# Four-row partitions and column halves in the last stage of a spectral convolution

## What was changed

A partition of the output slot held one image row of eight channels, so a store went in runs of 128 floats (512 B). Now partition (c, x) of 4 x 32 holds rows 4x to 4x+3 of channels c and c+4, so that each store has two runs of 512 floats (2 KB) per partition. The table `hinv` is laid out anew for this, as 64 output columns for each of the four rows r. In `rows`, each of the six products of 128 x 512 becomes four products of 64 x 256: two for r, and two halves, of which each takes four of the eight channels and writes one half of the partitions of the bank. The two evictions write the places r = 0, 1 and r = 2, 3 in place of even and odd channels.

```diff
--- before.py
+++ after.py
@@ -41,6 +41,7 @@
 JB = P // KS
 KB = JB * KS
 NB = -(-P // JB)
+RO = 4
 
 
 def constants():
@@ -55,9 +56,10 @@
     fw = np.concatenate([cos, -sin, sin, cos], 1)
 
     hh = np.stack([cos[:, order], -sin[:, order]], 2).reshape(P, 2 * MODES).T
-    hinv = np.zeros((P, 2, P))
-    hinv[:2 * MODES, 0] = hh
-    hinv[2 * MODES:, 1] = hh
+    hinv = np.zeros((2, 2 * MODES, RO, 2, P // RO))
+    for a in range(2):
+        hinv[a, :, :, a] = hh.reshape(2 * MODES, P // RO, RO).transpose(0, 2, 1)
+    hinv = hinv.reshape(P, 2, P)
     mask = np.tile(np.eye(C), (KQ, 1))
 
     place = np.zeros((P, NB, P))
@@ -128,7 +130,7 @@
         mask = t32[:, 6 * MODES + P:]
         asis, turned = t16[:, 0:P], t16[:, P:2 * P]
         gw = [t16[:, 2 * P:3 * P], t16[:, 5 * P:6 * P]]
-        hinv = [[t16[:, (n + i) * P:(n + i + 1) * P] for n in (3, 6)] for i in range(2)]
+        hinv = [t16[:, n * P:(n + 2) * P].rearrange("p (r m) -> p r m", r=RO) for n in (3, 6)]
         kt = sb("kt", [KB, C, KS])
 
         modes = sb("modes", [P, G, NK, 2, KYC, 2, B], F16)
@@ -142,7 +144,8 @@
         wraw = wflat.rearrange("p (o r n) -> p o r n", o=C, r=2)
         wpairs = wall[:, 0:NCH * SLOT].bitcast(F16).rearrange("p (c t r n o) -> p c t r n o", c=NCH, t=2, r=2, o=CH)
         NS = 8
-        ob = wall[:, 0:NS * OCT * W].rearrange("p (k c w) -> p k c w", k=NS, c=OCT)
+        ob = wall[:, 0:NS * OCT * W].rearrange("p (k u r w) -> p k r u w", k=NS, u=2, r=RO)
+        obs = wall[:, 0:NS * OCT * W].rearrange("p (k u n) -> p k u n", k=NS, u=2)
         pcs = wall[:, NS * OCT * W:NS * OCT * W + 2 * 512].bitcast(F16).rearrange("p (k t n) -> p k t n", k=2, t=2)
         wmax = sb("wmax", [P, 1])
         wscale = sb("wscale", [P, 1])
@@ -318,7 +321,7 @@
             return x[b, t * OCT:(t + 1) * OCT].rearrange("c h w -> h c w")
 
         def out_oct(t):
-            return out.rearrange("b (t c) h w -> (b t) h c w", t=NOCT)[t]
+            return out.rearrange("b (t u c) (x r) w -> (b t) (c x) u (r w)", t=NOCT, u=2, r=RO)[t]
 
         def steps(eng, step):
 
@@ -466,7 +469,7 @@
             def add(t, k):
                 pool.wait_ge(s_oe, t + 1)
                 pool.wait_ge(s_oo, t + 1)
-                pool.dma_start(out_oct(t), ob[:, k, :, :], accum_op=ALU.add).then_inc(s_os[k], 16)
+                pool.dma_start(out_oct(t), obs[:, k, :, :], accum_op=ALU.add).then_inc(s_os[k], 16)
 
             with pool.Fori(0, B * NOCT // NS) as u:
                 for k in range(NS):
@@ -667,8 +670,12 @@
                 pe.wait_ge(s_cl, t + 1)
                 for i in range(2):
                     wait(pe, s_oo if i else s_oe, t - 1)
-                    for n, (a, part) in enumerate(((0, 0), (1, 0), (0, 1))):
-                        mm = pe.matmul(ps_c2[i][k % 2][:, :], hinv[i][a], pcs[:, k % 2, part, :], start=n == 0, stop=n == 2)
+                    for r in range(2):
+                        for n, (a, part) in enumerate(((0, 0), (1, 0), (0, 1))):
+                            src = pcs[:, k % 2, part, :].rearrange("p (u s w) -> p s u w", u=2, s=2)
+                            for half in range(2):
+                                mm = pe.matmul(ps_c2[i][k % 2][half * 2 * MODES:(half + 1) * 2 * MODES, r * 2 * W:(r + 1) * 2 * W],
+                                               hinv[a][:, 2 * i + r, :], src[:, half], start=n == 0, stop=n == 2)
                     mm.then_inc(s_c2, 1)
 
             def image(b):
@@ -807,7 +814,7 @@
             def even(t, u, k):
                 act.wait_ge(s_c2, 2 * t + 1)
                 wait(act, s_os[k], 16 * u)
-                act.activation(ob[:, k, 0::2, :], ps_c2[0][k % 2][:, :].rearrange("p (q w) -> p q w", w=W), ACT.Copy,
+                act.activation(ob[:, k, 0:2, :, :], ps_c2[0][k % 2][:, :].rearrange("p (r u w) -> p r u w", r=2, u=2), ACT.Copy,
                                scale=wout[:, 0:1]).then_inc(s_oe, 1)
 
             def octets(u):
@@ -1049,7 +1056,7 @@
             def odd(t, u, k):
                 dve.wait_ge(s_c2, 2 * t + 2)
                 wait(dve, s_os[k], 16 * u)
-                dve.tensor_scalar(ob[:, k, 1::2, :], ps_c2[1][k % 2][:, :].rearrange("p (q w) -> p q w", w=W),
+                dve.tensor_scalar(ob[:, k, 2:4, :, :], ps_c2[1][k % 2][:, :].rearrange("p (r u w) -> p r u w", r=2, u=2),
                                   wout[:, 0:1], None, ALU.mult).then_inc(s_oo, 1)
 
             def octets(u):
```

## The program it belongs to

```python
x = x + conv9x9_depthwise(gn(x), L0_conv_weight)      # edge padding
y = gn(x)                                             # one group a channel
x_ft = rfft2(y, norm='ortho')[:, :, :32, :32]
modes = einsum('bixy,ioxy->boxy', x_ft, w)            # complex, 32 x 32 channels
out = x + irfft2(zero_pad(modes), s=(128, 128), norm='ortho')
```

## The kernel as it stood

| | us |
|---|---|
| median of 3 runs (lowest to highest) | 766.99 (766.56 to 768.01) |
| profiled execution, its own time | 767.85 |
| span of the profile | 766.2 |
| PE busy in the span | 651.9 |
| DVE busy | 544.9 |
| ACT busy | 465.9 |
| POOL busy | 269.2 |

### Its profile

One profiled execution on the slowest core, in us unless ns is written; L12 is line 12 of the kernel. 1 busy time (PEld: TensorE's weight loads), 2 busy tenths in 40 slices (PEclk: granted clock), 3 DMA queues, 4 the chain that ended last, 5 costly groups with the idle time before them and its releaser, 6 DMA issues. The chain is left out here.

```text
span 766.2 us, 19523 instructions
## 1 busy us (share of the span) xinstructions
PE 651.9 (85%) x6451; PEld 517.5 (68%) x6451; DVE 544.9 (71%) x1354; ACT 465.9 (61%) x1110; POOL 269.2 (35%) x440
## 2 busy tenths in 40 slices
PE   6988999899999999999999998499999866766730
PEld 3677888788787878778788886499976434434410
DVE  4667887997888888888888654999967545445430
ACT  4865665665887887787787674366647434434420
POOL 0000231232142242143134216455518655555550
PEclk9999999999999999999999999599999999999995
DMA  9499789546555555545545332000009999999999
GB/s 254 92 249 251 186 212 261 161 134 169 146 165 153 141 147 164 151 124 164 164 132 161 106 83 58 4 3 4 4 3 144 182 182 182 182 182 182 182 182 153
DMA packets 210246, 111.07 MB, mean 145 GB/s; under 512 B 5001, under 2 KB 209929, under 8 KB 210185
## 3 DMA queue, kind: packets, MB, share of 16 engines
q1 hardware_dynamic: 143625, 76.70, 38.0%
q0 software_dynamic: 66560, 33.56, 35.0%
HBM read 43.13 MB, written 67.11 MB: 144 GB/s over the span
## 5 line engine op out<-in xcount | busy, mean ns | idle before, releaser
L717 ACT ACTIVATE arena<-bank,bias_x,rstd_x 128x128 f32<-128x128 f32 x512 | 192.8, 458 | 63.4 <-PE bank L536 60.1
L536 PE MATMUL bank<-arena 128*128 128x128 f32 x1024 | 137.9, 278 | 0.9 <-ACT arena L702 0.9
L550 PE MATMUL bank<-arena 128*128 128x128 f32 x1024 | 136.5, 277 | 1.9 <-DVE arena L948 1.0
L671 PE MATMUL bank<-wall,t 128*128 128x512 f16 x384 | 95.1, 384 | 46.0 <-DVE wall L1046 46.0
L469 POOL DMA_DIRECT2D out_dram<-wall x64 | 99.5, 1555 | 87.2 <-issue 71.8
L550 PEld LDWEIGHTS bank<-arena 128*128 128x128 f32 x1024 | 125.5, 193 | 2.6 <-DVE arena L948 1.5
L536 PEld LDWEIGHTS bank<-arena 128*128 128x128 f32 x1024 | 124.4, 192 | 1.4 <-ACT arena L702 1.0
L872 DVE BATCH_NORM_STATS2 stat_x<-arena 128x6 f32<-128x256 f32 x256 | 95.5, 418 | 31.1 <-DMA arena<-in_x_dram 31.0
L948 DVE TENSOR_TENSOR arena<-arena,bank 128x512 f32<-128x512 f32 x128 | 87.1, 681 | 40.5 <-PE bank L550 39.7
L357 POOL TENSOR_TENSOR mstage<-mstage,dc 32x1 f32<-32x1 f32 x15 | 2.7, 181 | 298.7 <-ACT mstage L758 298.7
L953 DVE BATCH_NORM_STATS2 stat<-arena 128x6 f32<-128x256 f32 x256 | 98.0, 424 | 4.4
(11 more groups left out here) (106 smaller groups left out, 885.9 us busy)
## 6 DMA issues: line engine op xcount, KB each, us to landing
arena<-in_x_dram SPq DMA_DIRECT2D x64, 512.0 KB, 4.3
out_dram<-arena SPq DMA_DIRECT2D x128, 256.0 KB, 2.5
out_dram<-wall POOLq DMA_DIRECT2D x64, 512.0 KB, 19.9
wall<-in_w_real_dram SPq DMA_DIRECT2D x16, 256.0 KB, 6.3
wall<-in_w_imag_dram SPq DMA_DIRECT2D x16, 256.0 KB, 6.6
arena<-in_tables_band_dram SPq DMA_DIRECT2D x1, 711.0 KB, 4.2
t<-in_tables_dram SPq DMA_DIRECT2D x1, 256.0 KB, 6.1
t<-in_tables_dram SPq DMA_DIRECT2D x1, 176.0 KB, 2.4
```

Source lines behind the costliest of these rows:

```text
L536: mm = pe.matmul(ps_1[j % 2][:, q * P:(q + 1) * P], xs[:, e, c, :], tband[:, 0, c, :], start=True, stop=True)
L550: mm = pe.matmul(ps_2[k][:, q * W:(q + 1) * W], v[:, k, q, :], tband[:, 1, Q * jk + q, :], start=True, stop=True)
L671: mm = pe.matmul(ps_c2[i][k % 2][:, :], hinv[i][a], pcs[:, k % 2, part, :], start=n == 0, stop=n == 2)
L717: ac = act.activation(v[:, j % 2, q, :], ps_1[j % 2][:, q * P:(q + 1) * P], ACT.Identity, bias=bias_x[:, e, c:c + 1], scale=rstd_x[:, e, c ...
```

## On the chip

Faster: a run takes 2.7% less time than it did.

The kernel after takes 747.24 us (median of 4 runs, 745.38 to 748.43), the kernel before 767.43 us (median of 4, 766.56 to 768.01). The ratio is 0.9734 with a 95% interval of 0.9708 to 0.976: 20.2 us less.

What follows compares the result with a forecast made beforehand. Accumulating stores were taken to bound the last stage: 64 octets x (2.88 - 2.5) us = 24 us at most, less some start, so 767 - 22 = 745 us, 80% between 722 and 764 us.

Steps and rivals of the forecast that it cites:

- The accumulating stores bound the last stage, before and after: Last stage, from about 575 us: accumulating stores set the time, at 182 GB/s, one 512 KB octet in 2.88 us.
- The main cause: Last stage's stores: 256 packets of 2 KB in place of 1,024 of 512 B, 24 us less at most.
- How much a packet costs: Store queue: per-packet part of 45 ns unknown; period estimated one eighth less, 2.5 us, between 2.88 and 1.8 us.
- The prediction's own estimate by that section of the Trainium skill: Store packets: about 3 bus cycles beside each packet's beats; four of 19 cycles become one of 67, 12% less, 2.53 us.
- The column halves fit under the stores: Row transform, last stage: 24 products of 256 columns grow 1.46 us to perhaps 1.6 to 2.1 us, still under the stores.
- The halves run side by side: Row transform: pairs into two bank halves overlap, as at L572, four passes of 256 columns in 0.65 us.
- The price of the rival: Row products: halves run one after another, 1.3 us more, 3.1 us an octet, TensorE bounds, 779 us; slower 0.07.

## Review

### Why the prediction was right

The forecast was 745 us with 722 to 764 us; the kernel took 747.24 us against 767.43 us, 20.2 us less where 22 were forecast. Its terms, one by one:

- **The accumulating stores bound the last stage, before and after.** Right. The stage handles 64 octets, eight channels of one image each, with one store of 512 KB an octet. Before, the stores moved a constant 182 GB/s, which is 2.88 us an octet, while TensorE was busy for 13.5 of 20 us; after, a constant 206 GB/s, with both evictions still waiting for slots. With stores that do not add (one run, in packets of 4 KB), the same kernel took 711.54 us, TensorE never waited, and the last stage went from 175.0 to 141.1 us: some 34 us of the present time belong to that queue.
- **The main cause: the 512 KB accumulating store goes in 256 packets of 2 KB in place of 1,024 of 512 B, and fewer, longer packets cost less per byte.** Shown. With the store's runs alone put back from 2 KB to 512 B, all else of the change kept, the time was 767.42 us, a ratio of 0.9999 (0.9978 to 1.002) to the kernel before. With the store's runs alone changed in the kernel before, it was 747.44 us, as fast as the whole change (747.24 us). One part of the change is the whole of its gain, as far as times with intervals of some 2 us can tell.
- **How much a packet costs.** The prediction had no row for it and guessed 2.5 us an octet between its bounds of 1.8 and 2.88 us, as one eighth less (it is 13% less); measured were 2.545 us, 0.335 us or 12% less than 2.88. As far as the traces went, it was luck that the guess came this close. On one of 16 engines a packet passes in 16 x 512 B / 182 GB/s = 45.0 ns, with 1 KB in 83 ns (at 197 GB/s), with 2 KB in 159 ns (at 206 GB/s). That is 7 ns for the packet and 0.0742 ns for each byte; the 1 KB point was forecast from the other two before it ran. Every store had 512 KB, so a fixed time for each store, if there is one, is counted in the second number. The per-packet share is 16% of a 512 B packet and 4% of a 2 KB one. 64 octets x 0.335 us are 21.4 us; the last stage became 22.3 us shorter in the traces. The rest comes from its first row products, which took 1.50 us at the full clock in place of 2.74 us at a granted clock of 0.50 (1.2 GHz), so that the first store was issued 1.3 us sooner after the stage began. The prediction had no such term. By the Trainium skill, DMA: Bandwidth & Descriptors, "Why small descriptors are slow (HBM only)", a packet carries about 3 bus cycles beside its beats of 32 B; an estimate by it is 19, 35 and 67 cycles for the three sizes, and 45.0 ns for the first would make 82.9 and 158.7 ns of the others. The three measured rates agree with these ratios; the length of a cycle is not tested by them, as it is taken from the 45.0 ns. The prediction's own estimate by that section of the Trainium skill, 2.88 x 67 / 76, comes to 2.54 us and not to its 2.53.
- **Not the addresses.** With 512 B packets written to neighbouring places, 4 KB in a row for each partition, the rate was again 182 GB/s and the time 768.15 us. The number of packets decides, not how contiguous the output's addresses are.
- **Not GpSimd's time to issue.** This rival was not in the prediction: the issue of a store took 1,555 ns before and 1,205 ns after, and the difference of 0.35 us is close to the 0.335 us that an octet gained. But before the slots ran out GpSimd issued the same stores 1.79 us apart, and after its last issue (745.24 us before, 726.30 us after), with every engine idle, the queue went on at its own rate. So the rate is the queue's and not the issuer's. The two traces, before from 750 us and after from 732 us, by the busy times of PE, PEld, DVE, ACT and POOL, the granted clock, the DMA share and GB/s:

```profile
750.00:755.00 5.00, 0.00 (x0) 0.00 (x0) 0.00 (x0) 0.00 (x0) 0.00 (x0) 0.50 1.45 182
...
732.00:736.00 4.00, 0.00 (x0) 0.00 (x0) 0.00 (x0) 0.00 (x0) 0.00 (x0) 0.50 1.13 205
```

- **The column halves fit under the stores.** Right. 24 products of 256 columns took 1.44 us to the next group where six of 512 had taken 1.29 us (586.81 to 588.10 us), and the column products behind them took 0.15 us more as well; the free-running octet went from 1.79 to 2.08 us, below 2.545. The forecast of 1.6 to 2.1 us for the row products was a little too high. The cost is hidden: the kernel with the store alone changed was no faster (747.44 us).
- **The halves run side by side.** Right, and it was read from two lines: an operation of the first stage with the same form (pairs into the two halves of a bank) took 0.65 us for four passes of 256 columns where eight passes of 128 took 1.06 us. With all products sent to one half of the bank, a product took 114 ns in place of 60, the octet 3.39 us, and the time was 798.01 us. **The price of the rival, that the halves run one after another, missed:** the prediction gave it 779 us, by adding 1.3 us to an octet. It is 3.39 - 1.79 = 1.60 us: 1.45 us for the row products and 0.15 us for the column products, which had been left out.
- **The remainder.** The forecast lies 2 us under the median. An octet took 0.045 us more than forecast, which is 2.9 us in 64; the spread between runs of one kernel (745.38 to 748.43 us) is as large.

### What to carry to other kernels

Where a queue is full (a constant rate, a landing time of several transfers, evictions that wait for slots), divide its period by its packets before you ask what more bytes or fewer would do: two run lengths give the price of a packet and of a byte, and told here what a third between them would bring (83 ns for a packet of 1 KB). A layout that lengthens the runs of an accumulating store may well cost compute, as long as the free-running period of the engines stays under the period of the queue; here 0.29 us of 0.75 us slack were spent for nothing visible. Look for an operation of the planned form that the trace already has before you fear that smaller products run one by one.

### What the runs showed of the hardware

- One accumulating store of 512 KB at the steady rate takes 2.88, 2.66 and 2.545 us in packets of 512 B, 1 KB and 2 KB. The limit for long packets, estimated by the fitted line, is 16 / 0.0742 = 216 GB/s; by it, longer runs than 2 KB have little left to give (this was not run). The same bytes stored without adding moved at 251 GB/s, limited by TensorE and not by the queue, whose engines' share was 0.66.
- An accumulating store is cut where either side breaks: it went in 66,560 packets with 4 KB runs on the output's side and 512 B on SBUF's, and in as many with 4 KB on SBUF's side and 512 B on the output's. A plain store is not: with 4 KB in SBUF and 2 KB runs in the output it went in 8,192 packets of 4 KB, the accumulating one in 16,384 of 2 KB.
- GpSimd's own time to issue a store fell with the packets, from 1,555 ns (512 B; 1,456 ns where SBUF's side was the broken one) to 1,285 ns (1 KB), 1,205 ns (2 KB) and 730 ns (plain, 4 KB). It was never the bound here. With 512 B packets GpSimd also stood still for some 1.3 us ahead of each issue with nothing in the profile that it waited for (46.7 us in 35 waits between 600 and 700 us), with 2 KB packets only once; what held it stays open.
- 24 products of 64 x 256 into alternating halves of a bank took 60 ns each, a pair in 119 ns; into one half alone 114 ns each. The pair is thus about as long as one product, not free of cost but nearly so, and the next group of full-width weights began 0.2 us late behind them (the wait of the weight loads of L666). Products with half the columns in the same two halves, 80 of 64 x 128 just ahead of the last stage, took 4.80 us, 60 ns each as well: products shorter still would not have taken less time each.
- The granted clock in the first row products of the last stage was 0.50 in both traces with six products of 512 columns (2.74 and 2.64 us) and 1.00 in all six traces with 24 products of 256. TensorE had done the same ahead of them in all eight, 16 column products and 0.9 us of waiting. What makes the difference was not tested.
